# A fused non-local block: weighting six ticks behind the transposes, a ring of four pairs, two slots for x's parts

## What was changed

LAG goes from 4 to 6 ticks and RING from 3 to 4 pairs; as 9 pairs of a step are no multiple of 4, the ring is now indexed by a count of pairs that runs on over the steps. The copy of `ps_y` (T_YT = LAG) goes from tick 4 to 6, the transposes of y from 8 to 9, its rounding from 9 to 10, its low part from 10 to 11, and the first half of the last convolution from tick 13 to 14; the second half stays at 16. The reload ticks of g (`G_AT`) depend on LAG too. `x_hi` and `x_lo` get two slots in place of three, and their rounding waits for the matmuls of g two chunks earlier.

```diff
--- before.py
+++ after.py
@@ -49,15 +49,16 @@
     PAIR = 2
     PAIRS = BLOCKS // PAIR
     TURNED = 2
-    RING = 3
+    RING = 4
     XS = 3
+    HS = 2
     RES = 2
-    LAG = 4
+    LAG = 6
     GPARTS = 6
     GPART = BLOCKS // GPARTS
     assert GPART * MID == COLS and PART == BLOCKS // PARTS * MID
     assert MID == P and PIX == BLOCKS * MID and BLOCKS == GROUP * STEPS and PIX == UNITS * UNIT
-    assert UNITS % 2 == 0 and BLOCKS % PAIR == 0 and (STEP_DUBS * STEPS) % 2 == 0 and PAIRS % RING == 0
+    assert UNITS % 2 == 0 and BLOCKS % PAIR == 0 and (STEP_DUBS * STEPS) % 2 == 0
     assert STEPS % RES == 0 and STEPS % XS == 0 and STEPS % 2 == 0 and LAG <= PAIR * (RING - 1)
 
 
@@ -77,7 +78,7 @@
     assert all(EXP_FROM[q] > unit_tick[UNITS * (q + 1) - 1] for q in range(GROUP))
     LATE_THETA = 3
 
-    T_SUM, T_YT, T_TURN, T_HI, T_LO, T_OUT, T_STORE = 2, LAG, 8, 9, 10, (T_PROJ + 1, T_PROJ + 4), 1
+    T_SUM, T_YT, T_TURN, T_HI, T_LO, T_OUT, T_STORE = 2, LAG, 9, 10, 11, (T_PROJ + 2, T_PROJ + 4), 1
     PHI_AT = {8: (0,), 10: (1,), 12: (2,), 14: (3,), 16: (4,), 17: (5,)}
     HALF = STEPS // 2
 
@@ -125,8 +126,8 @@
         b3c = sb("b3c", [P, 1])
         b4c = sb("b4c", [P, KC])
         xc = sb("xc", [P, XS, KC, COLS])
-        x_hi = sb("x_hi", [P, XS, KC, COLS], F32R)
-        x_lo = sb("x_lo", [P, XS, KC, COLS], F32R)
+        x_hi = sb("x_hi", [P, HS, KC, COLS], F32R)
+        x_lo = sb("x_lo", [P, HS, KC, COLS], F32R)
         th_sum = sb("th_sum", [P, COLS])
         th_hi = sb("th_hi", [P, BLOCKS, MID], F32R)
         th_lo = sb("th_lo", [P, BLOCKS, MID], F32R)
@@ -239,21 +240,21 @@
             return prob[:, s % 2, 0:MOVED, :].rearrange("p q (r t a) -> p q r (t a)", r=QUADS, t=BLOCKS)[
                 :, :, :, PAIR * k * QUAD:PAIR * (k + 1) * QUAD]
 
-        def ring_moved(tensor, k):
-
-            return tensor[:, k % RING, 0:MOVED, :, :, :].rearrange("p q r j a -> p q r (j a)")
-
-        def ring_turned(tensor, k):
-
-            return tensor[:, k % RING, MOVED, :, :, :].rearrange("p r j a -> p j r a")
+        def ring_moved(tensor, pair):
+
+            return tensor[:, pair % RING, 0:MOVED, :, :, :].rearrange("p q r j a -> p q r (j a)")
+
+        def ring_turned(tensor, pair):
+
+            return tensor[:, pair % RING, MOVED, :, :, :].rearrange("p r j a -> p j r a")
 
         def turned_pair(steps_before, k):
 
             return ps_t[:, (PAIRS * steps_before + k) % TURNED, 0:PAIR * MID].rearrange("p (j r a) -> p j r a", j=PAIR, r=QUADS)
 
-        def ring_block(tensor, t):
-
-            return tensor[:, t // PAIR % RING, :, :, t % PAIR, :].rearrange("p q r a -> p (q r) a")
+        def ring_block(tensor, block):
+
+            return tensor[:, block // PAIR % RING, :, :, block % PAIR, :].rearrange("p q r a -> p (q r) a")
 
         def has_next(s, last):
             return not (last and s == STEPS - 1)
@@ -375,16 +376,16 @@
 
                 pool.wait_ge(x_loaded[c % XS], 16 * (STEPS // XS * n + c // XS + 1))
 
-                pool.wait_ge(g_staged, STEPS * n + c - XS + 1)
+                pool.wait_ge(g_mm, STEPS * n + c - HS + 1)
                 pool.wait_ge(ones_ready, 1)
-                nc.gpsimd.tensor_tensor(x_hi[:, c % XS, :, :].rearrange("p k (q m) -> p (k q) m", m=MID),
+                nc.gpsimd.tensor_tensor(x_hi[:, c % HS, :, :].rearrange("p k (q m) -> p (k q) m", m=MID),
                                         xc[:, c % XS, :, :].rearrange("p k (q m) -> p (k q) m", m=MID),
                                         ones[:, :, :].broadcast_to([P, KC * GROUP, MID]), ALU.mult).then_inc(x_rounded, 1)
 
             def rest_of_chunk(n, c):
 
                 pool.wait_ge(x_rounded, STEPS * (n - 1) + c + 1)
-                nc.gpsimd.tensor_tensor(x_lo[:, c % XS, :, :], xc[:, c % XS, :, :], x_hi[:, c % XS, :, :].bitcast(F32),
+                nc.gpsimd.tensor_tensor(x_lo[:, c % HS, :, :], xc[:, c % XS, :, :], x_hi[:, c % HS, :, :].bitcast(F32),
                                         ALU.subtract).then_inc(x_ready, 1)
 
             def rest_of_theta(n, c):
@@ -419,7 +420,7 @@
                     if t % PAIR == 1:
                         k = t // PAIR
                         pool.wait_ge(hi0_ready, PAIRS * g_step + k + 1)
-                        nc.gpsimd.tensor_tensor(ring_moved(pt_lo, k), moved_pair(s, k), ring_moved(pt_hi, k).bitcast(F32),
+                        nc.gpsimd.tensor_tensor(ring_moved(pt_lo, PAIRS * g_step + k), moved_pair(s, k), ring_moved(pt_hi, PAIRS * g_step + k).bitcast(F32),
                                                 ALU.subtract).then_inc(lo0_ready, 1)
                     for i, (c, at) in enumerate(proj):
                         if t == X_AT[0] + 4 * i:
@@ -459,7 +460,7 @@
                 for k in range(KC):
                     cols = slice(k * MID, (k + 1) * MID)
                     last = three(dst, (w_hi[:, which, cols], w_lo[:, which, cols]),
-                                 (x_hi[:, c % XS, k, :], x_lo[:, c % XS, k, :]), k == 0, k == KC - 1)
+                                 (x_hi[:, c % HS, k, :], x_lo[:, c % HS, k, :]), k == 0, k == KC - 1)
                 last.then_inc(done, 1)
 
             def project_part(c, part, prologue=False):
@@ -486,11 +487,11 @@
                 if u % 2:
                     last.then_inc(scores_ready, 1)
 
-            def weigh(key):
+            def weigh(steps_before, key):
 
                 cols = slice(key * MID, (key + 1) * MID)
                 return three(ps_y[:, 0:COLS].rearrange("p (q a) -> p q a", a=QUAD), (g[:, key, 0, :], g[:, key, 1, :]),
-                             (ring_block(pt_hi, key), ring_block(pt_lo, key)), key == 0, key == BLOCKS - 1)
+                             (ring_block(pt_hi, BLOCKS * steps_before + key), ring_block(pt_lo, BLOCKS * steps_before + key)), key == 0, key == BLOCKS - 1)
 
             def turn_y(steps_done):
                 pe.wait_ge(yt_copied, steps_done)
@@ -575,14 +576,14 @@
                             pe.wait_ge(yt_copied, g_step)
                         if s == 0 and key % GPART == 0:
                             pe.wait_ge(g_back[key // GPART], 16 * (n + 1))
-                        weigh(key)
+                        weigh(g_step, key)
                     elif not first:
                         key = BLOCKS - LAG + t
                         if s == 1 and key % GPART == 0:
                             pe.wait_ge(g_back[key // GPART], 16 * (n + 1))
                         pe.wait_ge(lo_ready, PAIRS * (g_step - 1) + key // PAIR + 1)
                         pe.wait_ge(lo0_ready, PAIRS * (g_step - 1) + key // PAIR + 1)
-                        mm = weigh(key)
+                        mm = weigh(g_step - 1, key)
                         if t == LAG - 1:
                             mm.then_inc(attended, 1)
                     if t == T_TURN and first:
@@ -612,7 +613,7 @@
                 key = BLOCKS - LAG + t
                 pe.wait_ge(lo_ready, PAIRS * (steps - 1) + key // PAIR + 1)
                 pe.wait_ge(lo0_ready, PAIRS * (steps - 1) + key // PAIR + 1)
-                mm = weigh(key)
+                mm = weigh(steps - 1, key)
             mm.then_inc(attended, 1)
             turn_y(steps)
             for k in range(KC):
@@ -678,9 +679,9 @@
             def round_chunk(c):
 
                 act.wait_ge(x_loaded[c % XS], 16 * (c // XS + 1))
-                if c >= XS:
-                    act.wait_ge(g_mm, c - XS + 1)
-                nc.scalar.activation(x_hi[:, c % XS, :, :], xc[:, c % XS, :, :], ACT.Copy).then_inc(x0_rounded, 1)
+                if c >= HS:
+                    act.wait_ge(g_mm, c - HS + 1)
+                nc.scalar.activation(x_hi[:, c % HS, :, :], xc[:, c % XS, :, :], ACT.Copy).then_inc(x0_rounded, 1)
 
 
             act.dma_start(w1[:, :, :], w1t.rearrange("(k p) c -> p k c", p=P)).then_inc(w1_loaded, 16)
@@ -713,11 +714,11 @@
                     k = t // PAIR
                     if t % PAIR == 0:
                         act.wait_ge(turned, PAIRS * g_step + k + 1)
-                        nc.scalar.activation(ring_turned(pt_hi, k), turned_pair(g_step, k), ACT.Copy).then_inc(hi_ready, 1)
+                        nc.scalar.activation(ring_turned(pt_hi, PAIRS * g_step + k), turned_pair(g_step, k), ACT.Copy).then_inc(hi_ready, 1)
                     else:
                         if t == 1:
                             act.wait_ge(block_moved, 16 * MOVES * (g_step + 1))
-                        nc.scalar.activation(ring_moved(pt_hi, k), moved_pair(s, k), ACT.Copy).then_inc(hi0_ready, 1)
+                        nc.scalar.activation(ring_moved(pt_hi, PAIRS * g_step + k), moved_pair(s, k), ACT.Copy).then_inc(hi0_ready, 1)
                     if t == T_HI and not first:
                         round_y(g_step, s - 1)
                     if t in EXP_AT and has_next(s, last):
@@ -800,7 +801,7 @@
 
 
                 dve.wait_ge(hi_ready, PAIRS * steps_before + k + 1)
```

(4 more changed lines are left out.)

## The computation

```python
x_g = conv1x1(x, w3, b3); x_theta = conv1x1(x, w1, b1); x_phi = conv1x1(x, w2, b2)
x_g = x_g.reshape(B, -1, C_MID)
x_theta = x_theta.reshape(B, -1, C_MID)
x_phi = x_phi.reshape(B, C_MID, -1)
att = jnp.einsum('bnc,bcm->bnm', x_theta, x_phi)
att = jax.nn.softmax(att, axis=-1)
y = jnp.einsum('bnm,bmc->bnc', att, x_g)
y = y.reshape(B, C_MID, H, W)
return x + conv1x1(y, w4, b4)
```

## The kernel as it stood

| what | before |
|---|---|
| median of 3 runs | 1317.9 us (1313.85 to 1318.32) |
| profiled execution, its own time | 1317.96 us |
| its span | 1316.1 us |
| PE busy | 1269.8 us, 96% |
| DVE busy | 1023.0 us, 78% |
| ACT busy | 905.1 us, 69% |
| POOL busy | 799.8 us, 61% |

### Its profile

How to read it: one execution, slowest core, us unless ns; L and a number is a source line. 1 busy time by engine, 2 the same in 40 slices (tenths; PEclk the granted TensorE clock), 3 DMA queues, 4 the chain that set the end, 5 groups by cost and what they waited for, 6 DMA issues and landing times.

```text
span 1316.1 us, 23234 instructions
## 1 busy us (share of the span) xinstructions
PE 1269.8 (96%) x7632; PEld 1234.5 (94%) x7632; DVE 1023.0 (78%) x2266; ACT 905.1 (69%) x2024; POOL 799.8 (61%) x616
## 2 busy tenths in 40 slices
PE   7799999999999999999999999999999999999996
PEld 7699999999999999999999999999998999999986
DVE  6777788778877788787877877888787877887882
ACT  4567677767776676677667767676767776676774
POOL 2267575666656666567666766567575675744454
PEclk9899999999999999999999999999999999999998
DMA  5656547664486445845557556666556566466453
GB/s 152 173 140 190 157 109 208 167 182 129 120 234 182 138 130 141 252 139 138 152 155 218 144 148 164 169 176 166 159 164 173 150 178 169 125 183 156 118 128 102
DMA packets 134678, 209.79 MB, mean 159 GB/s; under 512 B 22944, under 2 KB 79264, under 8 KB 134560
## 3 DMA queue, kind: packets, MB, share of 16 engines
q1 hardware_dynamic: 106976, 167.84, 47.3%
q10 hardware_dynamic: 27584, 40.46, 10.1%
HBM read 57.21 MB, written 37.75 MB: 72 GB/s over the span
## 4 chain that ended last, share of the span: by engine, by line
PE 66%; DVE 12%; SPq 9%; DMA 4%; POOL 3%; ACT 3%; issue 3%; ACTq 0%
PE ps_s L445 10%; PE ps_s L447 10%; PE ps_s L446 10%; PE ps_y L445 8%; PE ps_y L447 8%; PE ps_y L446 8%; DVE quads L810 6%; SPq L292 5%; PE ps_t L567 5%; PE ps_s L453 4%; DVE prob L781 4%; DMA prob<-quads 3%; SPq L283 3%; POOL pt_lo L422 2%; POOL phi_lo L404 1%
## 5 line engine op out<-in xcount | busy, mean ns | idle before, releaser
L422 POOL TENSOR_TENSOR pt_lo<-prob,pt_hi 128x512 fp32r<-128x512 f32 x432 | 559.6, 1297 | 378.8 <-ACT pt_hi L720 378.2
L781 DVE TENSOR_SCALAR_CACHE_REDUCE prob<-ps_s 128x768 f32<-128x768 f32 x432 | 408.2, 948 | 99.0 <-PE ps_s L447 59.1
L644 ACT ACTIVATE prob<-prob,neg_max 128x768 f32<-128x768 f32 x432 | 402.4, 931 | 39.7 <-DVE neg_max L787 37.4
L445 PE MATMUL ps_y<-pt_hi,g 128*128 128x384 f32 x864 | 334.7, 387 | 19.2 <-POOL pt_lo L422 9.8
L720 ACT ACTIVATE pt_hi<-prob 128x512 fp32r<-128x512 f32 x432 | 271.9, 629 | 109.9 <-DMA prob<-quads 91.7
L445 PE MATMUL ps_s<-phi_hi,th_hi 128*128 128x384 f32 x864 | 299.9, 347 | 6.0 <-DVE prob L781 4.6
L447 PE MATMUL ps_y<-pt_hi,g 128*128 128x384 f32 x864 | 296.3, 343 | 0.0
L446 PE MATMUL ps_y<-pt_lo,g 128*128 128x384 f32 x864 | 295.8, 342 | 0.0
L446 PE MATMUL ps_s<-phi_lo,th_hi 128*128 128x384 f32 x864 | 292.9, 339 | 0.0
L447 PE MATMUL ps_s<-phi_hi,th_lo 128*128 128x384 f32 x864 | 292.5, 339 | 0.0
L716 ACT ACTIVATE pt_hi<-ps_t 128x256 fp32r<-128x256 f32 x432 | 164.4, 381 | 174.4 <-PE ps_t L567 166.8
(11 more groups left out here) (90 smaller groups left out, 1337.5 us busy)
## 6 DMA issues: line engine op xcount, KB each, us to landing
prob<-quads SPq DMA_DIRECT2D x384, 144.0 KB, 3.2
prob<-quads SPq DMA_DIRECT2D x480, 72.0 KB, 2.0
prob<-quads ACTq DMA_DIRECT2D x288, 72.0 KB, 3.2
xc<-x SPq DMA_DIRECT2D x48, 384.0 KB, 5.4
g_rows<-g_stage SPq DMA_DIRECT2D x48, 384.0 KB, 4.3
g<-g_rows SPq DMA_DIRECT2D x48, 384.0 KB, 6.4
res<-x SPq DMA_DIRECT2D x48, 384.0 KB, 4.3
out<-res ACTq DMA_DIRECT2D x47, 384.0 KB, 4.2
```

The source lines that it names most:

```text
L422: nc.gpsimd.tensor_tensor(ring_moved(pt_lo, k), moved_pair(s, k), ring_moved(pt_hi, k).bitcast(F32), ALU.subtract).then_inc(lo0_ready, 1)
L445: nc.tensor.matmul(dst, w_pair[0], x_pair[0], start=begin, stop=False)
L644: nc.scalar.activation(prob[:, s % 2, q, cols], prob[:, s % 2, q, cols], ACT.Exp, bias=neg_max[:, s % 2, q:q + 1], accum_out=part_sum[:, s ...
L781: nc.vector.tensor_scalar(prob[:, s % 2, q, part * 2 * UNIT:(part + 1) * 2 * UNIT].rearrange("p (u c) -> p u c", u=2), ps_s[:, at:at + 2, ...
```

## A guess before measuring

TensorE, busy 96% of the span, was taken as the bound. 46 x 1.07 = 49 us, less 5.5, 6 and about 2, gave +36 us on 1317.9: 1354 us, range 1333 to 1368.

## On the chip

The kernel needs nearly the same time, 0.24% more.

| what | before | after |
|---|---|---|
| median | 1317.2 us (20 runs, 1313.85 to 1322.45) | 1320.7 us (20 runs, 1318.58 to 1322.27) |
| ratio after / before | | 1.0024, 95% interval 1.0015 to 1.0032 |
| span of the profiled execution | 1316.1 us | 1318.3 us |

What follows compares the result with a forecast made beforehand.

Steps and rivals of the forecast that it cites:

- The mechanism: At tick 6 the first new weighing waits for the ps_y copy, behind tick 5's exponential, one score unit covering: 1.07 us.
- The size of the wait: TensorE's weighing at tick 6 starts at 725.63 instead of 724.56, 1.07 us late, with 0.41 us from copy end to weighing.
- The number of steps: 46 steps with a ps_y copy and exponentials each pay 1.07 us at tick 6, 49 us in all.
- the way to the other side: Later waits and block moves absorb the delayed copy; only removed waits count, about 1307 us; faster given 0.05.
- What the change takes away: TensorE waits removed or absorbed: 5.5 us for GpSimd, 6 for old copies, about 2 for small waits.
- 5.5 us of waits for GpSimd: TensorE's pt_lo waits that the longer lag removes: 9.8 us, less 4.3 us in the last step, about 5.5 us.
- 6 us for the old copy: TensorE's waits for the copy of ps_y into y_t at tick 4, 6.1 us, go away.
- 2 us besides: Small TensorE waits that the delay at tick 6 absorbs, about 2 us.
- The x slots: Two slots should cost nothing: each is used two chunks before its rewrite, mostly a step or more earlier.
- the convolution's second half: One tick less behind the first output: about half a microsecond of risk in a few steps.

## Afterwards

### Why the prediction missed

The prediction was slower by 36 us, 1354 us; the kernel took 1320.7 us against 1317.2.

**The main cause.** The copy of `ps_y` that went from tick 4 to tick 6 makes TensorE wait 0.66 us in the step, and this costs time in the 34 steps that also project: 28 of them at 0.64 us and 6 at 0.83 us, 22.9 us. Some 20 us were won elsewhere: 7.3 us from a wait of 1.04 us for GpSimd in the fifth step of seven images, 6.2 us from one of 1.03 us at tick 4 of the first step of six images, about 4 us in the twelve steps without projections, and 2.7 us in the first and the last step and the start, of which no run shows that the change brought them. 22.9 - 20.3 is within 0.4 us of the 2.2 us between the two spans. That cost and gain nearly cancel is chance: the two have different causes. Split another way, the longer lag without y's later steps took 1323.9 us, and y's later steps without the lag took the kernel before from 1317.6 to 1312.6 us. That the copy is the cause is shown: with only the copy moved ahead of the exponential of tick 5 the changed kernel took 1306.1 us, and with only the first new weighing put off behind one more score unit 1307.2 us, both 13 to 15 us less, and in both the second to fifth steps of an image became 0.5 us shorter.

**The mechanism was right.** I had said that the copy would stand behind the exponential of tick 5 and that TensorE, with one score unit in place of two between the last old and the first new weighing, would wait for it. Both are so. With TensorE's last old weighing moved 1.05 us earlier and ScalarE's order left, the gap stayed at 0.7 us; with the copy ahead of the exponential 0.5 of the 0.66 us went, and the remaining 0.16 us are the shorter distance on TensorE: with both moved the gap was gone.

**The size of the wait was wrong: 1.07 us foretold, 0.66 us measured.** The largest part, 0.26 us, is the time from the end of the copy to the weighing. I took 0.41 us from the one place where the profile showed such a wait; it is 0.15 us in an ordinary step (copy until 727.77, weighing at 727.92). The place was the first step of an image, in which the weighing has one wait more, for the reload of g. The trace has the wait instructions of TensorE's queue one after the other there: the one on the copy at 695.35, the one on g at 695.61, the matmul at 695.72; at 727.81 there is only one ahead of the matmul. The extra wait accounts for only a part: in all seven such steps of the changed kernel the two stand 0.11 us apart and copy to weighing takes 0.26 us, against 0.14 us in the 40 ordinary steps. In the kernel before they stand 0.26 us apart in two of seven steps, the one that I read among them, and 0.11 to 0.15 us in the others; why is open. The Trainium skill's "Perfetto Trace Analysis", section "Identifying Dependency Chains", says that an instruction with waits on several engines may have EventSemaphore instructions put ahead of it; the trace agrees, with two of them ahead of this matmul and one at 727.81. The remaining 0.15 us between 1.07 and 0.66 us are the copy's own place: I let it start 0.05 us after the end of the exponential's accumulator read, and it starts 0.10 us before it (727.30 against 727.40). 46 x 0.4 us are some 19 us of the error.

**The number of steps was wrong: 46 foretold, 34 paid.** In twelve steps (the last of images 0 to 6 and five of the last image) there are no projections, TensorE has less to do, and ahead of tick 14 it waits for VectorE anyway: the gap at tick 6 is there, and the step is no longer. With the lag alone lengthened the last steps of images 0 to 6 took 24.16 us, with the gap of 0.64 us in them, against 24.14 us before. In that kernel the time from the transposes of tick 12 to those of tick 16 fell by the same 0.64 us, from 4.09 to 3.45 us. With the gap cut by 0.5 us the last steps of the images even took 24.3 us in place of 24.0 us: 0.48 us came back ahead of tick 14, and 0.33 us at the start of the step, where VectorE waits for GpSimd to finish the step before. And with the two score units of tick 5 only 0.54 us later, those steps alone grew, by 0.9 us in images 0 to 6 and 0.5 us in most of the last image, while the steps that project did not move. This is 12 x 0.64 = 8 us of the error. The prediction named it as the way to the other side, for all steps; it holds for a quarter of them.

**What the change takes away was sized too small: 13.5 us foretold, 20 us measured, 2.7 us of them not shown to be the change's.** I took 5.5 us of waits for GpSimd and 6 us for the old copy from the table of waits, and 2 us besides. The table puts 0.77 us on the wait of the fifth step, as the profile still shows the transpose ahead of it as running in the wait's beginning; from start to start of the matmuls it is 1.04 us. And the gaps before the transposes of tick 14 in steps without projections, and y's later steps as a gain, were not in the sum at all; y's later steps alone, on the kernel before, gave 5 us.

**The x slots and the convolution's second half** were foretold to cost nothing or little. No wait on either showed in the trace, and in the steps that project every other stretch from transposes to transposes adds up to what it was; they were not run apart.

**What stays open.** The very first step was 1.8 us shorter after, but this step was 27.3 to 30.3 us long over the kernels tried without a pattern that I can name. With the gap cut, GpSimd ended the fifth step 0.3 us later against TensorE and held the start of the last step; the traces show this, but no run tested it.

### What to carry to other kernels

When a pipeline's lag is changed, look at what else is tied to that tick: here the hand-over of an accumulator moved to a place where ScalarE had an exponential in front of it and TensorE less work to cover it, and that ate what the lag had won. Before multiplying a stall by the number of steps, sort the steps by what paces them, and take the latency of a hand-over from many ordinary steps and not from one place, with as many waits ahead of the instruction as in the one that you forecast. One moved call put it right: with the copy ahead of the exponential of tick 5 the longer lag gave 0.9% (1306.1 us against 1318.0 before).

### What I had not expected of the hardware

- A second wait in TensorE's queue costs time: in all seven such places of the changed kernel the matmul started 0.26 us after the end of the copy that it waited for, with one wait instruction 0.14 us after it in 40 places. In two of seven places of the kernel before the two wait instructions stood 0.26 us apart (695.35 and 695.61).
- From the start of the last matmul of a group to the start of a ScalarE instruction that waits for it, 0.38 us (718.23 to 718.61, with the copy ahead of the exponential); from the end of that instruction to the matmul that waits for it, 0.14 us. The Trainium skill's "Perfetto Trace Analysis", section "Per-engine timelines", has a ScalarE instruction end in the profile with the acknowledged write, and the semaphore's update spread after it; these 0.14 us are what the trace shows between the two.
- Where several things end together, the profile can name the wrong releaser: of 47 waits put down to VectorE's `pt_lo` and 40 to GpSimd's, all 40 and all but one of the 47 vanished when only the copy was moved on ScalarE.
